# Last additions of products and one-hot sums moved from VectorE to TensorE, with token order and engine orders changed

### What does this kernel compute?

```python
x = x + attn(layernorm(x))        # gated linear recurrence, 16 heads of 16, short convolution
x = x + xattn(ctx, ctx, layernorm(x))   # long convolution of k*v pairs, weighted by the query
x = x + ffn(layernorm(x))         # 32 experts, the best 4 per token
```

```python
kv  = jnp.einsum('bhil,bhjl->bijhl', k_, v_)            # k_ and v_ are the same array
out = irfft(rfft(kv) * rfft(kernel))[..., :L] + kv * D
out = jnp.einsum('bijhl,bhil->bjhl', out, q_)           # sum over i, 8 terms
...
top_w, top_i = jax.lax.top_k(softmax(x @ router_w.T), 4)
```

### Which lines change?

The second and third additions of the products are now made by TensorE: sixteen accumulations of four matmuls each, with a strided slice of the products as the stationary operand and the identity as the moving one, take the place of four transposes. Since each slice comes out with tokens in (row, head) order, the residual stream is kept in that order from the start: the input is permuted on the host, ScalarE's copies to and from the recurrence (which needs the true order) permute on the way, and the output is permuted back on the host. The one-hot sum per token is no longer made; the rank products take the four one-hot rows one by one, and the sum per expert reads all of them. The order of work in the bodies of all engines is dealt anew, over one more stage (NG + 6 instead of NG + 5).

```diff
 # TensorE, products
+            def sums_of_rows(dst, q):
+                n = NQ * XD
+                for k in range(4):
+                    last = nc.tensor.matmul(dst, prod_f[:, k * n + q:(k + 1) * n:NC * G], ident,
+                                            start=(k == 0), stop=(k == 3))
+                return last
...
-                    cv_ready.done(pe, i - 3)
+                    redd.done(pe, i - 3)
                     for b in range(G):
                         for c in range(NC):
-                            last = nc.tensor.transpose(as_tok(pT)[:, b, c * P:(c + 1) * P],
-                                                       cv[:, (c * G + b) * P:(c * G + b + 1) * P], ident)
+                            last = sums_of_rows(as_tok(pT)[:, b, c * P:(c + 1) * P], c * G + b)
                     last.then_inc(y2_tr.sem, 1)
 # TensorE, ranks
-                        nc.tensor.matmul(bank, TRI[:, 0, :], sel[:, b, :], start=True, stop=False)
-                        for e_ in range(b):
-                            nc.tensor.matmul(bank, TRI[:, 1, :], sel[:, e_, :], start=False, stop=False)
-                        last = nc.tensor.matmul(bank, TRI[:, 1, :], cum[:, :], start=False, stop=True)
+                        nc.tensor.matmul(bank, TRI[:, 1, :], cum[:, :], start=True, stop=False)
+                        for k in range(TOPK):
+                            for e_ in range(b):
+                                nc.tensor.matmul(bank, TRI[:, 1, :], OH[:, e_, k * E:(k + 1) * E], start=False, stop=False)
+                            last = nc.tensor.matmul(bank, TRI[:, 0, :], OH[:, b, k * E:(k + 1) * E], start=False, stop=(k == TOPK - 1))
 # VectorE
-                    sum_products(i - 4, 0)
-                    sum_products(i - 4, 1)
...
-                    sum_rows()
+                    prods_of5.done(dve, i - 4)
+                    sum_products(i - 4, 0)
...
-                        nc.vector.tensor_reduce(sel[:], OH[:, :, :].rearrange("p b (k e) -> p b e k", k=TOPK), AX.X, ALU.add)\
-                            .then_inc(rt.sem, 1)
...
-                        nc.vector.tensor_reduce(selg[:], sel[:, :, :].rearrange("p b e -> p e b"), AX.X, ALU.add)\
+                        nc.vector.tensor_reduce(selg[:], OH[:, :, :].rearrange("p b (k e) -> p e (b k)", k=TOPK), AX.X, ALU.add)\
 # ScalarE (one of the permuting copies; three others likewise)
-                        nc.scalar.activation(xnT[:, c, :, KC - 1:], as_chan(pV)[:, c, :].rearrange("p (b t) -> p b t", b=G),
+                        nc.scalar.activation(xnT[:, c, :, KC - 1:].rearrange("p b (h j) -> p b h j", j=XD),
+                                             as_chan(pV)[:, c, :].rearrange("p (b j h) -> p b h j", b=G, j=XD),
                                              ACT.Copy).then_inc(xnT_ready.sem, 1)
 # every engine
-            for i in range(NG + 5):
+            for i in range(NG + 6):
                 body(i)
 # host, input and output
+a["x"].reshape(B, XH, XD, C).transpose(0, 2, 1, 3).reshape(B, T, C)
+r.results[0]["out_0"].reshape(B, XD, XH, C).transpose(0, 2, 1, 3).reshape(B, T, C)
```

More of the change, by code:

```diff
@@ L155, in program @@
         PART3 = taken[0]
-        qT, cv, hn, hT = (high(G * C) for _ in range(4))
+        qT, hn, hT = (high(G * C) for _ in range(3))
         PART4 = taken[0]
@@ L465, in body @@
             def body(i):
+                if active(i, 1):
+                    aggr[0].done(pool, i - 1)
+                    xn_ready.done(pool, i - 2)
+                    norm_factors(i - 1, 0)
                 if active(i, 4):
[L467 to L472, removed]
-                if active(i, 3):
[L474 to L478, removed]
+                    aggr[1].done(pool, i - 4)
+                    norm_factors(i - 4, 1)
+                if active(i, 5):
+                    aggr[2].done(pool, i - 5)
+                    norm_factors(i - 5, 2)
+                if active(i, 3):
+                    y_mm.done(pool, i - 4, 8)
+                    ctx_in.done(pool, i - 3)
                     pool.nop(nofuse=True)
@@ L483, in body @@
                                                 ALU.mult).then_inc(pairs.sem, 1)
-                if active(i, 5):
-                    pay_ready.done(pool, i - 5)
-                    place_step.done(pool, i - 5, 4)
+                if active(i, 6):
+                    weight_step.done(pool, i - 6, 3)
                     pool.nop(nofuse=True)
                     for q in range(G * TOPK):
[L489 to L492, removed]
+                        pool.indirect_dma_start(out=xs_dram, out_offset=bass.IndirectOffsetOnAxis(place[:, (i - 6) % 2, q:q + 1], 0),
+                                                in_=payload(i - 6)[:, q, :], in_offset=None).then_inc(scattered[(i - 6) % 2], 16)
+                if active(i, 2):
+                    gam_out.done(pool, i - 2)
                     pool.nop(nofuse=True)
                     pool.memset(gam.rearrange("p (q t) -> p q t", t=T)[:, :, 0:1], 0.0).then_inc(gam_ready.sem, 1)
-            for i in range(NG + 5):
+            for i in range(NG + 6):
                 body(i)
@@ L555, in body @@
             def body(i):
+                if active(i, 4):
+                    h_ready.done(pe, i - 4)
+                    transposed(hn, pT, h_tr)
+                    hT_ready.done(pe, i - 4)
+                    for b in range(G):
+                        for k in range(NC):
+                            last = nc.tensor.matmul(logits_f[:, b * E:(b + 1) * E], as_chan(hT)[:, k, b * T:(b + 1) * T],
+                                                    WRT[:, k, :], start=(k == 0), stop=(k == NC - 1))
+                    last.then_inc(lg_mm.sem, 1)
@@ new lines, in body @@
+                if active(i, 3):
+                    q2_ready.done(pe, i - 3)
+                    transposed(xq, pT, q2_tr)
+                if active(i, 1):
+                    og_ready.done(pe, i - 2)
+                    if first(i - 1):
+                        pe.wait_ge(const_in[1], 16 * 2)
+                    by_token(pQ, feature, WQK[:, :, 0:C], q_mm)
+                    xc_ready.done(pe, i - 1)
+                    if first(i - 1):
+                        pe.wait_ge(const_in[2], 16 * 3)
+                    by_channel(pV, WIG, sg, ig_mm)
@@ new lines, in body @@
+                if active(i, 2):
+                    pairs.done(pe, i - 2)
+                    if first(i - 2):
+                        pe.wait_ge(toep_ready, 2)
+                    toeplitz(0)
+                if active(i, 4):
+                    rt.done(pe, i - 4, 4)
+                    for b in range(G):
+                        bank = ranks[:, b * E:(b + 1) * E]
+                        nc.tensor.matmul(bank, TRI[:, 1, :], cum[:, :], start=True, stop=False)
[3 more added lines that the diff above has]
+                            last = nc.tensor.matmul(bank, TRI[:, 0, :], OH[:, b, k * E:(k + 1) * E], start=False, stop=(k == TOPK - 1))
+                    last.then_inc(rank_mm.sem, 1)
@@ new lines, in body @@
+                if active(i, 1):
+                    kv_step.done(pe, i - 1)
+                    if first(i - 1):
+                        pe.wait_ge(const_in[2], 16 * 3)
+                    by_channel(pK, WG, sg, gam_mm)
+                if active(i, 2):
+                    o_step.done(pe, i - 2, 7)
+                    transposed(o, pT, o_tr)
+                    if first(i - 2):
+                        pe.wait_ge(toep_ready, 2)
+                    toeplitz(1)
+                if active(i, 1):
+                    kv_ready.done(pe, i - 1)
+                    transposed(kv, pX, kv_tr)
@@ L561, in body @@
                 if active(i, 2):
+                    gated.done(pe, i - 2)
+                    if first(i - 2):
+                        pe.wait_ge(const_in[5], 16 * 2)
+                    by_token(pM, lambda k, b: as_chan(yo)[:, k, b * T:(b + 1) * T], WO, wo_mm)
                     y_out.done(pe, i - 2, 1)
@@ L571, in body @@
                     toeplitz(3)
+                if active(i, 3):
+                    redd.done(pe, i - 3)
+                    for b in range(G):
+                        for c in range(NC):
+                            last = sums_of_rows(as_tok(pT)[:, b, c * P:(c + 1) * P], c * G + b)
+                    last.then_inc(y2_tr.sem, 1)
+                if active(i, 0):
+                    xnT_ready.done(pe, i)
+                    if first(i):
+                        pe.wait_ge(const_in[1], 16 * 2)
+                    by_token(pK, feature, WQK[:, :, C:2 * C], k_mm)
+                if active(i, 1):
+                    mem_ready.done(pe, i - 1)
+                    for b in range(G):
+                        for c in range(NC):
+                            last = nc.tensor.matmul(as_tok(pM)[:, b, c * P:(c + 1) * P], as_chan(mem)[:, c, b * T:(b + 1) * T],
+                                                    center, start=True, stop=True)
```

(263 more changed lines are left out.)

218 lines of the change are left out of this document (13 added, 205 removed).

### What did one profiled run look like?

One profiled execution on the slowest core, in us unless ns is written; L12 is line 12 of the kernel. 1 busy time (PEld: TensorE's weight loads), 2 busy tenths in 40 slices (PEclk: granted clock), 3 DMA queues, 4 the chain that ended last, 5 costly groups with the idle time before them and its releaser, 6 DMA issues.

```text
span 533.1 us, 9454 instructions
## 1 busy us (share of the span) xinstructions
PE 391.4 (73%) x2259; PEld 340.2 (64%) x2260; DVE 386.8 (73%) x1045; ACT 261.4 (49%) x556; POOL 255.6 (48%) x336
## 2 busy tenths in 40 slices
PE   1876988878877887877837121799999999999300
PEld 1665977767776776767636020688888888888200
DVE  2396799999999999999896841255555555555398
ACT  3557584778677687776647120334343434333000
POOL 2050151606828468274773765165656565655400
PEclk9897999999899999999878555799999999999755
DMA  8956500000201102011020937564444444440298
GB/s 300 360 177 234 240 20 2 20 1 2 93 10 47 59 1 94 12 44 61 2 84 12 375 132 266 153 194 151 143 145 144 144 140 148 146 134 0 77 405 306
DMA packets 36179, 67.68 MB, mean 127 GB/s; under 512 B 6563, under 2 KB 27184, under 8 KB 35376
## 3 DMA queue, kind: packets, MB, share of 16 engines
q1 hardware_dynamic: 28464, 49.93, 28.4%
q0 software_dynamic: 7680, 17.33, 9.0%
HBM read 43.37 MB, written 28.05 MB: 134 GB/s over the span
## 4 chain that ended last, share of the span: by engine, by line
DVE 45%; PE 27%; issue 12%; POOL 9%; ACT 3%; DMA 3%; POOLq 1%; DVEq 0%; SPq 0%; ACTq 0%
PE pB L710 10%; PE pC L723 5%; POOL z_scratch L503 5%; DVE prod L958 4%; DVE prod L969 4%; DVE prod L961 4%; DVE WGU L1265 3%; DVE WGU L1076 3%; DVE st L946 3%; POOL xs_scratch L489 3%; PE pA L702 3%; PE pA L532 2%; PE pA L540 2%; DVE TOEP L1002 2%; PE pY L718 1%
## 5 line engine op out<-in xcount | busy, mean ns | idle before, releaser
L503 POOL DMA_INDIRECT z_scratch<-YB,scol x96 | 94.4, 984 | 77.0 <-issue 53.2
L710 PE MATMUL pB<-WGU,YB 128*128 x384 | 99.7, 382 | 0.0
L710 PEld LDWEIGHTS pB<-WGU,YB 128*128 128x128 f32 x384 | 73.4, 192 | 10.2 <-issue 0.2
L1240 DVE COPY YB<-pY 128x128 f32<-128x128 f32 x96 | 27.9, 291 | 59.9 <-PE pY L718 59.7
L910 ACT ACTIVATE YB<-pB 128x128 f32<-128x128 f32 x96 | 26.6, 278 | 90.6 <-PE pB L710 89.4
L548 PE MATMUL pY<-YB,TOEP 128*128 128x144 f32 x256 | 58.6, 311 | 15.7 <-ACT YB L784 15.2
L723 PE MATMUL pC<-WDN,YB 128*128 x192 | 57.9, 384 | 0.0
L456 POOL TENSOR_SCALAR rs<-mv 128x2 f32<-128x2 f32 x24 | 7.1, 296 | 101.6 <-DVE mv L950 97.8
L548 PEld LDWEIGHTS pY<-YB,TOEP 128*128 128x128 f32 x256 | 41.2, 195 | 19.5 <-ACT YB L784 18.2
L482 POOL TENSOR_TENSOR YB<-ctx_f 128x512 f32<-128x512 f32 (+3 forms) x64 | 46.6, 763 | 0.3 <-issue 0.3
L904 ACT ACTIVATE YB<-pA 128x256 f32<-128x256 f32 x96 | 36.9, 384 | 17.7 <-PE pA L702 17.7
(11 more groups left out here) (168 smaller groups left out, 938.3 us busy)
## 6 DMA issues: line engine op xcount, KB each, us to landing
WGU<-z_scratch SPq DMA_DIRECT2D x16, 512.0 KB, 10.5
YB<-xs_scratch SPq DMA_DIRECT2D x48, 136.0 KB, 2.1
prod<-xs_scratch SPq DMA_DIRECT2D x48, 136.0 KB, 2.1
WGU<-in_w_gu SPq DMA_DIRECT2D x1, 4614.0 KB, 15.1
xs_scratch<-zeros SPq DMA_DIRECT2D x1, 4352.0 KB, 22.8
WDN<-in_w_dn SPq DMA_DIRECT2D x1, 4096.0 KB, 15.6
X<-in_x SPq DMA_DIRECT2D x8, 256.0 KB, 2.9
ctx_f<-in_ctx_t SPq DMA_DIRECT2D x8, 256.0 KB, 2.6
```

Source lines behind the costliest of these rows:

```text
L503: pool.indirect_dma_start(out=z_dram, out_offset=bass.IndirectOffsetOnAxis(scol[:, u:u + 1], 0), in_=res[u % NR], in_offset=None, bounds_c ...
L710: last = nc.tensor.matmul(pB[:, (u % 2) * 512:(u % 2) * 512 + 2 * INNER], xgT[u % 2][:, k * P:(k + 1) * P], WGU_E[:, bass.ds(e * NC + k, 1 ...
L1240: nc.vector.tensor_copy(hidT[u % 2], pY[:, u % 2, 0:P]).then_inc(hidT_ready, 1)
```

### How long did it take before?

| | |
|---|---|
| median of three runs | 532.9 us (532.18 to 532.97) |
| profiled execution, time | 534.98 us |
| profiled execution, span | 533.1 us |
| PE busy | 391.4 us, 73% |
| DVE (VectorE) busy | 386.8 us, 73% |
| ACT (ScalarE) busy | 261.4 us, 49% |
| POOL (GpSimd) busy | 255.6 us, 48% |

### What happened to the run time?

The edit cost 3.4% of the run time.

The changed kernel takes 551.96 us (550.58 to 552.31), the kernel before on the same chip 532.93 us: a ratio of 1.034 with a 95% interval of 1.031 to 1.037. It is slower by 19 us. The profiled execution spans 549.9 us against 533.1 us; the two profiled runs lie 17 us apart, the medians 19 us.

The account below looks back on a forecast made before the run. VectorE was taken to set the pace, 31.49 us busy of 33.11 us per group in the first 333 us. 532.9 - 13.6 (eight groups) + 3 (end of stage) = 522 us, range 511 to 533 us.

Parts of the forecast that it names:

- VectorE is relieved of 2.5 us per group: First 333 us, steady stretch: additions and one-hot work taken off VectorE, net 2.5 us, leaving it some 29 us busy.
- Sixteen matmuls take about 4.5 us: TensorE per group: sixteen matmuls replace four transposes (0.66 us); with nine more rank products it is about 30.6 us busy.
- The period falls to about 31.4 us: Steady stretch: VectorE and TensorE nearly level, neither packed without gaps; time per group falls from 33.11 us, gaining 1.7 us.
- 1.7 us over eight groups, 13.6 us: First 333 us: the gain per group counted for all eight groups of two sequences, 13.6 us off the kernel.
- 3 us more at the end of the stage: Last group, path to the last scatter: sums of 6.5 us replace 3.5 us of additions and transposes, 3 us more.
- Nothing counted for the new order of work, one stage deeper: Pipeline fill and drain: the new order can move them either way by a few us; counted as nothing.
- The strongest other side: Weight loads of every fourth element double TensorE's passes: over 34 us per group, ending near 541 us; slower had chance 0.15.

### Why was the prediction wrong?

I forecast 522 us, a gain of 11 us; the kernel took 552 us, a loss of 19 us. The main cause is one price: the stationary operand of the new sums on TensorE is read at every fourth float32 element, 16 bytes apart, and that doubles the time of the thirty-two matmul passes of a group, from 3.78 us (contiguous) to 7.67 us. With the elements made contiguous and not one instruction moved, the changed kernel took 527.0 us instead of 552.0 us (0.987 and 1.034 of the kernel before): 25 us hang on the stride alone. The sums took wrong elements in that run, so it tells the price and isn't a version to use.

- *VectorE is relieved of 2.5 us per group*: right. Its busy time in the steady period went from 31.49 to 29.01 us.
- *Sixteen matmuls take about 4.5 us, by four others of the same size that took 1.13 us*: this is the step that failed. The others read contiguous weights. The new ones, with weights 16 bytes apart, took 7.67 us, so TensorE rose to 33.17 us per group instead of 30.6. (With contiguous weights they took 3.78 us: for that layout 4.5 us was somewhat too much, since 1.13 us is the length of one short burst with its start and end.)
- *The period falls to about 31.4 us*: it rose to 34.76 us. With contiguous elements it was 30.90 us, but that is no proof of the reasoning on the two engines: with VectorE's old additions put back and all else of the change kept, the five steady intervals already fell from 33.3 to 32.4 us on average, and with the contiguous sums to 31.8 us. So relieving VectorE gave 0.6 us per group on average (1.5 us at most in one interval, and in one of them a loss of 1.0 us), not the 1.7 us of the forecast. What the prediction didn't see is that the sums lie on a ring (sums, younger matmuls, ScalarE, VectorE's products, the next sums), so that 3.89 us more of passes made the period 3.86 us longer.
- *1.7 us over eight groups, 13.6 us*: too many groups. Counted between the first additions of the products of one group and the next, there are five intervals at the steady pace and two in the drain. Even with contiguous elements the five gained 7.6 us (166.4 to 158.8 us) and the two nothing (51.6 us in both). With the fast loads the kernel gains 7 us, not 11.
- *3 us more at the end of the stage, because TensorE comes from idleness and the last group's sums take 6.5 us*: near in size (3.4 us), partly by luck. With contiguous elements the reason holds: the last sums took 6.54 us, 4.0 us of it at a granted clock of 0.50 (1.2 GHz) after 7.40 us of idleness, and the end grew by 2.2 us. In the changed kernel they took 7.73 us, hardly more than the 7.67 us of the steady stretch: there the stride sets the price, with idleness or without.
- *Nothing counted for the new order of work, one stage deeper*: near in size, wrong in what it does. With VectorE's old additions kept, the new order took 529.9 us, together with the token order, rank products and copies, 4 us less than the kernel before on that chip (534.1 us). With the new sums it is a condition: in the old order they took 551.0 us even with contiguous elements, and 581.0 us with stride 4. VectorE stood still there before the addition to the residual stream, 35.8 and 63.8 us in all, against 13.5 and 37.0 us in the new order.
- *The strongest other side, slow strided loads, over 34 us per group, 541 us*: the mechanism that came true. The period was 34.76 us, though TensorE was busy for only 33.17 us of it: the ring above sets it. The time was 11 us too low. Of the 17 us by which the profiled runs differ, the five steady intervals make 8.6 us, close to the 8 us of that forecast; the last two intervals, which grew by 5.9 us, and the end of the stage, by 3.4 us, make most of the rest. I had nothing in the rows that priced such a load, and gave all slower outcomes a chance of 0.15.

### What carries over to other kernels?

Before sums move from VectorE to TensorE, look at how the stationary operand lies: in this kernel passes with float32 weights 16 bytes apart took twice as long (7.67 us against 3.78 us for thirty-two), with weights 8 bytes apart only 5% longer (3.98 us). Price a new matmul by a row with the same layout, not only the same size, and where the trace has none, treat the doubled price as a case of its own. When work moves from one engine to another, also ask what the engine that gave it away does until the result is back: with contiguous elements the kernel took 551.0 us in the old order and 527.0 us in the new one (which also has the other parts of the change), and VectorE's wait for the sums fell from 35.8 to 13.5 us.

### What did the runs show of the hardware?

Thirty-two passes whose float32 weights (128 elements per partition) lie 4 bytes apart took 3.78 us, and nearly the same at 8 bytes (3.98 us); at 16 bytes they took 7.67 us and at 32 bytes 7.83 us. So the cost steps up between 8 and 16 bytes and hardly grows behind. It may depend on whether two elements come from the same 16 bytes; that is a reading of four strides, not shown, and a distance of 12 bytes wasn't tried.

The time of the strided passes hardly depended on the clock here. The last group's sums began at a granted clock of 0.50 (1.2 GHz), after 7.40 us of idleness of TensorE. With weights 16 bytes apart they took 7.73 us at a mean clock of 0.76, against 7.67 us at 1.00 throughout; with contiguous weights 6.54 us at a mean of 0.57, against 3.78 us at 1.00.

The Trainium skill, page "Advanced Engine Details and Errata", section "SBUF Cachelines", says that SBUF has lines of 16 bytes and that at least two accesses have to fall on a line to hide its latency. The four strides of this case agree with that: two elements per line at stride 2, one at strides 4 and 8.

Its page "SBUF — State Buffer" adds, in a note in the section "Door 1: The DMA port swizzle (why `[64,N]` ≈ `[32,N]`)", that four fp32 is how far one can stride for free. If that means a stride of four, the trace differs: it cost a factor of two here.
